# Experts in 56 tiles of 256 rows and then 23 tiles of 128 rows, in a retention and mixture-of-experts kernel

## The chip, the cores and the metric

The kernel runs on one core of a Trainium2 chip. The metric is the device time of one execution in microseconds (us). Each version is executed several times and the median is compared. A core has five engines that run their own instruction streams and wait for each other on semaphores: TensorE (PE in the profile, with its weight loads as PEld), VectorE (DVE), ScalarE (ACT), GpSimd (POOL) and SyncE (SP), which here issues most DMAs.

## The reference

8192 tokens (8 sequences of 1024) of 128 features, all in float32. The input is layer-normalised to `xn`. One branch is a retention layer with 16 heads (`s`), the other a mixture of 8 experts (`g`). The output is `x + s * silu(moe)`.

```python
logits = x_flat @ gate_w.T + gate_b
top_w, sel = jax.lax.top_k(logits, 2)
rw = jax.nn.softmax(top_w, axis=-1)
...
h = gelu(x_flat @ w1[e] + b1[e])      # 128 -> 512
y = h @ w2[e] + b2[e]                 # 512 -> 128
out = sum over the two chosen experts of rw * y
```

Each token is needed by two experts only, so 16384 rows go through an expert. How many rows each expert gets depends on the data.

## The kernel before

The work runs in four stages. **Normalisation and gate** (to about 60 us): the tokens are read in 16 groups of 512, normalised, transposed and multiplied with the gate. **Retention** (to about 318 us): 32 slots of 256 tokens, a software pipeline over all engines. **Experts** (about 320 to 597 us): 72 tiles. **Last stage** (to the end): the two results of each token are read back, added, put through silu, multiplied and stored.

While retention runs, POOL sorts the rows by expert. From the counts of rows per expert (`tot`) lines 380 to 389 work out how many tiles of 256 rows each expert needs (rounded up) and where its rows begin (`first`). Each expert is thus padded to a multiple of 256 rows; the sum can't exceed 72 tiles (`NET`, line 20), and all 72 are always run. Lines 391 to 398 list the tiles that may hold unused rows (the last one of each expert and those behind the last expert, 16 in all), and SP fills these with zeros through a loop that reads the list (lines 270 to 273). Lines 406 to 412 turn ranks into row numbers. Then POOL sends every row (128 features, then the destination, the code of the second expert and the two weights) with 128 indirect DMAs to its place in `xs_d` (lines 420 to 426). Once `routed` is set SP reads all experts' weights into `stagef` (lines 276 to 284).

In the expert stage SP loads for each tile its rows (line 295) and a copy of its expert's weights from `stagef` (line 300) into one of four buffers. For tile g:

- TensorE transposes the rows into one bank (`turn_rows`, line 1118), does layer 1 in four pieces of 128 hidden features (line 1128), and layer 2 as four accumulated products for each 128 rows (line 1137). In its stream the order is layer 1 of g+1, transposition of g+2, layer 2 of g (lines 1144 to 1150).
- ScalarE copies the transposed rows from the bank to `xT` (`turn_in`, line 604), which layer 1 waits for (semaphore `rows_T_kept`), and applies gelu with the bias (line 611).
- VectorE takes the four extra words of each row (line 836), derives weight and destination from them (lines 844 to 851), adds the bias of layer 2 (line 856) and multiplies by the weight (line 862).
- POOL sends the result rows to `y_d` by indirect DMA, 128 rows each (line 445), and in 16 of the turns adds a bias row to part of `s_all` (`add_beta`, line 451).

Every fp32 product of 128 x 128 stationary weights shows up in the trace as two matmul instructions; a transposition as one. The order on each engine is written out by hand; nothing is planned by a scheduler. The helper `turns` runs a body once with the number 0 and then in a loop of the hardware; what stands behind it is unrolled.

## Time and profile before

| | us |
|---|---|
| median of 3 runs (653.22 to 658.01) | 657.93 |
| the profiled execution | 653.47 |
| its span, from first to last instruction | 651.2 |
| PE busy | 534.4 (82%) |
| PEld busy | 465.7 (72%) |
| DVE busy | 432.1 (66%) |
| ACT busy | 332.2 (51%) |
| POOL busy | 330.6 (51%) |

The share of a busy engine is over the whole span, which is made of stages with different limits; a stage has to be read by itself. The page's list of DMAs has 578.0 KB for the weights of a tile and 132.0 KB for its rows. The results of a tile are 256 rows of 512 bytes, and a quarter of a 256.0 KB load of `x` falls to a tile in 64 of the 72.

### The profile page before, as it was taken

What the parts mean: (1) busy time and instruction counts of PE and PEld (TensorE: products, weight loads), DVE (VectorE), ACT (ScalarE), POOL (GpSimd) and SP (SyncE); (2) the same over time, 40 slices, a digit from 0 to 9 for tenths busy, and PEclk for the clock granted to TensorE, in tenths of its full rate; (3) what the DMA queues carried; (4) which work ended last, traced back from release to release, by engine and by line L of the source; (5) the groups of instructions that cost most, each with busy time, mean ns of one, the idle gap of its engine ahead of it and who ended that gap; (6) DMA issues with size and microseconds to landing.
All of it is one profiled execution on the core that took longest, in us unless ns stands there. A gap on an engine that the chain in (4) does not pass through costs nothing.

```text
span 651.2 us, 24494 instructions
## 1 busy us (share of the span) xinstructions
PE 534.4 (82%) x8812; PEld 465.7 (72%) x8812; DVE 432.1 (66%) x1312; ACT 332.2 (51%) x897; POOL 330.6 (51%) x367
## 2 busy tenths in 40 slices
PE   4766888789999998998689999999999999996000
PEld 4665656677777777776489999999999999995000
DVE  6658588699999999998425455455554554553576
ACT  5644555466665666666254545545545445443121
POOL 7530340777777777720026656665666555665000
PEclk9978899799999999999789999999999999999555
DMA  9500035932222222250037777777777777770897
GB/s 282 173 9 17 12 93 132 269 103 70 73 73 68 71 70 71 66 195 2 9 107 248 243 236 246 247 247 254 248 236 253 245 239 247 238 250 24 252 292 229
DMA packets 101730, 104.86 MB, mean 161 GB/s; under 512 B 13862, under 2 KB 87089, under 8 KB 101568
## 3 DMA queue, kind: packets, MB, share of 16 engines
q1 hardware_dynamic: 88672, 83.41, 41.0%
q0 software_dynamic: 8704, 17.06, 8.1%
q10 hardware_dynamic: 4320, 3.93, 1.8%
q8 instruction: 21, 0.34, 0.2%
q14 instruction: 13, 0.11, 0.1%
HBM read 34.16 MB, written 24.44 MB: 90 GB/s over the span
## 4 chain that ended last, share of the span: by engine, by line
PE 69%; ACT 8%; issue 7%; DVE 6%; DMA 6%; SPq 2%; POOL 1%; ACTq 0%; POOLq 0%; DVEq 0%
PE bank L1128 20%; PE bank L1137 20%; PE bank L996 6%; PE bank L1012 5%; ACT qz L494 4%; DMA work<-y_d 4%; PE bank L974 3%; PE bank L957 3%; PE bank L983 3%; PE bank L1031 3%; PE bank L1118 3%; ACT qk L488 2%; DMA xall<-in_x 2%; ACT sqr L529 1%; DVE bst L649 1%
## 5 line engine op out<-in xcount | busy, mean ns | idle before, releaser
L445 POOL DMA_INDIRECT y_d<-work,yi x144 | 140.4, 975 | 159.2 <-DVE work L862 127.5
L425 POOL DMA_INDIRECT xs_d<-work,posu x128 | 123.5, 965 | 57.0 <-issue 38.7
L1128 PE MATMUL bank<-work 128*128 128x256 f32 x576 | 139.2, 385 | 2.8 <-ACT work L611 2.4
L1137 PE MATMUL bank<-work 128*128 128x128 f32 x1152 | 141.0, 276 | 0.5 <-DVE work L856 0.5
L1137 PEld LDWEIGHTS bank<-work 128*128 128x128 f32 x1152 | 135.0, 193 | 0.8 <-DVE work L856 0.7
L856 DVE TENSOR_TENSOR work<-bank,work 128x256 f32<-128x256 f32 x72 | 30.6, 424 | 132.3 <-PE bank L1137 132.3
L1128 PEld LDWEIGHTS bank<-work 128*128 128x128 f32 x576 | 105.5, 193 | 15.2 <-issue 2.6
L611 ACT ACTIVATE work<-bank,work 128x256 f32<-128x256 f32 x288 | 112.8, 481 | 0.4 <-PE bank L1128 0.4
L604 ACT ACTIVATE work<-bank 128x256 f32<-128x256 f32 x72 | 27.7, 384 | 138.2 <-PE bank L1118 138.2
L494 ACT ACTIVATE qz<-bank,tab 128x256 f32<-128x256 f32 x128 | 50.3, 476 | 72.2 <-PE bank L983 72.2
L739 DVE TENSOR_TENSOR xall<-bank,tab 128x512 f32<-128x512 f32 x128 | 78.9, 675 | 0.0
L723 DVE RECIPROCAL rstd<-stdv 128x256 f32<-128x256 f32 x32 | 55.3, 1729 | 7.5 <-ACT stdv L541 7.5
L862 DVE TENSOR_TENSOR work<-work,weight 128x256 f32<-128x256 f32 x72 | 43.7, 608 | 2.5
L996 PE MATMUL bank<-qz,qk 32*64 32x128 f32 x2048 | 42.3, 285 | 0.0
L996 PEld LDWEIGHTS bank<-qz,qk 32*64 32x64 f32 x2048 | 33.9, 133 | 10.6 <-issue 10.0
L948 PE MATMUL bank<-wqk,xin 128*128 128x256 f32 x128 | 38.0, 421 | 4.1 <-DVE dst L696 4.1
L1012 PE MATMUL bank<-xall 128*32 128x64 f32 x2048 | 37.3, 224 | 3.2 <-issue 2.8
L514 ACT ACTIVATE xall<-vpl 64x128 f32<-64x128 f32 x128 | 39.1, 305 | 1.3 <-ACT vpl L503 0.2
L1012 PEld LDWEIGHTS bank<-xall 128*32 128x32 f32 x2048 | 31.9, 111 | 9.4 <-issue 9.4
L957 PE MATMUL bank<-wvc,xin 128*128 128x128 f32 x128 | 22.4, 299 | 12.1 <-ACT qk L488 12.0
L369 POOL TENSOR_SCALAR work<-xall,bmv,rstd 128x128 f32<-128x128 f32 x32 | 24.9, 791 | 13.2 <-issue 13.2
L631 ACT ACTIVATE work<-work 128x512 f32<-128x512 f32 x16 | 10.1, 630 | 42.1 <-DVE work L882 42.1
(139 smaller groups left out, 787.2 us busy)
## 6 DMA issues: line engine op xcount, KB each, us to landing
work<-stagef SPq DMA_DIRECT2D x72, 578.0 KB, 3.5
work<-xs_d SPq DMA_DIRECT2D x72, 132.0 KB, 3.1
xall<-in_x SPq DMA_DIRECT2D x32, 256.0 KB, 3.7
work<-y_d SPq DMA_DIRECT2D x32, 256.0 KB, 4.3
out<-work SPq DMA_DIRECT2D x16, 256.0 KB, 3.3
xin<-s_all ACTq DMA_DIRECT2D x30, 128.0 KB
y_d<-work,yi POOLq DMA_INDIRECT x144, 2.9
tab<-tables SPq DMA_DIRECT2D x1, 2242.0 KB, 9.9
```

Of the source, the lines that this page charges most:

```text
L425: eng.indirect_dma_start(xs_d, bass.IndirectOffsetOnAxis(ap=posu[:, t, k:k + 1], axis=0), xn[:, t, :], None).then_inc(sem(f"rows_sent{j % ...
L445: eng.indirect_dma_start(y_d, bass.IndirectOffsetOnAxis(ap=yi[:, b, s:s + 1], axis=0), yb[:, b, s, :], None, bounds_check=TOPK * TOK - 1, ...
L494: ins = eng.activation(qz[:, par, hh], BB[:, 0:2 * P], ACT.Identity, scale=T("hmask")[:, hh:hh + 1])
L611: eng.activation(hT[:, par, c], BS[c][:, par * ET:(par + 1) * ET], ACT.Gelu, bias=wb[:, b, FF + c:FF + c + 1]).then_inc(sem("hidden"), 1)
L723: eng.reciprocal(rstd[:], stdv[:]).then_inc(sem("gn_rstd"), 1)
L739: eng.tensor_tensor(prob[:, par, g].rearrange("p (b t) -> p b t", t=CH), BS[g][:].rearrange("p (b t) -> p b t", t=CH), causal, ALU.mult).t ...
L862: eng.tensor_tensor(yb[:, b], ya[:], weight[:, b].rearrange("p (s o) -> p s o", o=1).broadcast_to([P, ES, DM]), ALU.mult).then_inc(sem("we ...
L957: ins = mm(BB[:, a * DM:(a + 1) * DM], xin[:, par, a * P:(a + 1) * P], wvc[:], start=True, stop=True)
L996: ins = mm(BS[g][CH * pr:CH * pr + CH, c * 128:(c + 1) * 128], qk[f, par, 1, t], qz[f, par, pr::2, t], start=True, stop=True)
L1012: mm(BR[f, t], vexp[:, par, c, g].rearrange("p u w -> p (u w)")[:, 16 * u:16 * u + 32], prob[:, par, g, o:o + CH], start=(c == 0 and u == ...
L1128: mm(BS[c][:, par * ET:(par + 1) * ET], wb[:, b, c * P:(c + 1) * P], xT[:, par], start=True, stop=True).then_inc(sem("layer1"), 1)
L1137: ins = mm(bank[:, s * DM:(s + 1) * DM], hT[:, par, c, s * P:(s + 1) * P], wb[:, b, W1W + c * DM:W1W + (c + 1) * DM], start=(c == 0), stop ...
```

## The change

There are two kinds of tiles. The first 56 (`NFULL`) are full tiles of 256 rows and hold only whole groups of 256 rows of an expert. What is left of each expert is rounded up to 128 rows and goes to 23 half tiles of 128 rows (`NHALF`), which follow them. Both numbers are constants that fit any routing. The rows that pass TensorE are 56 x 256 + 23 x 128 = 17280 instead of 72 x 256 = 18432.

- **Zeroing.** Only half tiles can hold unused rows; all 23 are filled with zeros by 12 DMAs that don't wait for the routing.
- **Routing.** POOL computes two counts and two sums instead of one, and picks one of two shifts for each row. A row carries a fifth extra word: both experts' codes instead of one.
- **VectorE's row words.** The copy `mt` is gone. `take_meta` of tile g+2 does the comparison of both codes (one instruction), the destination, the two products and their sum; `finish` only makes the destination an integer.
- **Half tiles.** They are unrolled. TensorE has one transposition, four pieces of 128 columns and four products. ScalarE has four gelus of 128 columns. The copy of the transposed rows is not ScalarE's but VectorE's there (`turn_in(g)` in VectorE's block), behind `finish` of g-2 and `take_meta` of g. POOL has one indirect DMA. Weights are loaded for each half tile as for a full one.
- **The reload of x** is spread over 13 turns with up to five groups of 128 tokens instead of 16 with four.

```diff
-NET = -(-((TOK * TOPK + NE * (ET - 1)) // ET) // EB) * EB
-ROW = DM + 4
+NFULL = (TOK * TOPK - NE * (ET - 1)) // ET // EB * EB
+NHALF = (TOK * TOPK + NE * (P - 1)) // P - ES * NFULL
+NET = NFULL + NHALF
+NF4 = NFULL // EB
+ROW = DM + 5
 W1W, W2W = FF + FC, FF + DM
 WROW = W1W + W2W
 LG = 4
 LB = 4
 XB = 8
 SB = 8
+XT = 5
 NLN = NT // LG
-NZ = NE + NET - TOK * TOPK // ET
...
-            eng.wait_ge(sem("zero_tiles"), 1)
-            with eng.Fori(0, NZ) as j:
-                g = eng.value_load(zt[0:1, ds(j, 1)], min_val=0, max_val=NET + NZ - 1)
-                eng.dma_start(xs_d[ds(g * ET, ET), :].rearrange("(s p) d -> p s d", p=P), zero[:]).then_inc(sem("xs_zeroed"), 16)
+            for h in range(0, NHALF, ES):
+                rows = min(ES, NHALF - h)
+                eng.dma_start(xs_d[NFULL * ET + h * P:NFULL * ET + (h + rows) * P, :].rearrange("(s p) d -> p s d", p=P), zero[:, 0:rows]).then_inc(sem("xs_zeroed"), 16)
...
-            def tile_loads(i, b):
+            def tile_loads(i, b, s=ES):
                 g = EB * i + b
+                at = g * ET if s == ES else NFULL * ET + (g - NFULL) * P
                 if due(g - EB + 1):
                     eng.wait_ge(sem("rows_turned"), g - EB + 1)
-                    eng.wait_ge(sem("meta_kept"), g - EB + 1)
-                eng.dma_start(xr[:, b], xs_d[ds(g * ET, ET), :].rearrange("(s p) d -> p s d", p=P)).then_inc(sem(f"rows_read{b}"), 16)
+                    eng.wait_ge(sem("dest_row_kept"), g - EB + 1)
+                    eng.wait_ge(sem("weights_paired"), g - EB + 1)
+                eng.dma_start(xr[:, b, 0:s], xs_d[ds(at, s * P), :].rearrange("(s p) d -> p s d", p=P)).then_inc(sem(f"rows_read{b}"), 16)
                 e = eng.value_load(tmap[0:1, ds(g, 1)], min_val=0, max_val=NE - 1)
...
-            with eng.Fori(1, NLN + 1) as i:
+            with eng.Fori(1, NF4 - 1) as i:
                 for b in range(EB):
                     tile_loads(i, b)
-                eng.dma_start(by_tile_of(xall)[:, ds((i - 1) * LG, LG), :], by_tile(x)[:, ds((i - 1) * LG, LG), :]).then_inc(sem("x_again"), 16)
-            for i in range(NLN + 1, NET // EB):
-                for b in range(EB):
-                    tile_loads(i, b)
-
-
+                x_again((i - 1) * XT, XT)
             for b in range(EB):
-                for s in range(ES):
-                    eng.wait_ge(sem(f"results_sent{b}{s}"), 16 * NET // EB)
+                tile_loads(NF4 - 1, b)
+            x_again((NF4 - 2) * XT, NT - (NF4 - 2) * XT)
+            for g in range(NFULL, NET):
+                tile_loads(g // EB, g % EB, 1)
+
+
+            for b in range(EB):
+                eng.wait_ge(sem(f"results_sent{b}1"), 16 * NF4)
+                eng.wait_ge(sem(f"results_sent{b}0"), 16 * len(range(b, NET, EB)))
...
-            eng.tensor_copy(xn[:, :, DM + 1], mr2[:]).then_inc(sem("row_parts"), 1)
+            eng.tensor_copy(xn[:, :, DM + 1], mr[:]).then_inc(sem("row_parts"), 1)
+            eng.tensor_copy(xn[:, :, DM + 2], mr2[:]).then_inc(sem("row_parts"), 1)
...
+            def whole(to, a, size, up):
+                step(eng.tensor_scalar(to[:], a[:], 1.0 / size, up / size - 0.5 + 0.5 / size, ALU.mult, ALU.add))
+                step(eng.tensor_scalar(to[:], to[:], MAGIC, None, ALU.add))
+                step(eng.tensor_scalar(to[:], to[:], MAGIC, None, ALU.subtract))
+
+            def sum_below(to, a):
+                step(eng.tensor_tensor(tri[:], T("elt").rearrange("p (a b) -> p a b", b=NE),
+                                       a[:].rearrange("p (o e) -> p o e", o=1).broadcast_to([P, NE, NE]), ALU.mult))
+                step(eng.tensor_tensor(tri4[:], tri[:, :, 0:4], tri[:, :, 4:8], ALU.add))
+                step(eng.tensor_tensor(tri2[:], tri4[:, :, 0:2], tri4[:, :, 2:4], ALU.add))
+                step(eng.tensor_tensor(to[:], tri2[:, :, 0], tri2[:, :, 1], ALU.add))
+
+            whole(full, tot, ET, 0.0)
+            sum_below(full_before, full)
+            step(eng.tensor_tensor(full_upto[:], full_before[:], full[:], ALU.add))
+            step(eng.tensor_scalar(full_upto[:], full_upto[:], float(NFULL), None, ALU.min))
+            step(eng.tensor_scalar(full_before[:], full_before[:], float(NFULL), None, ALU.min))
+            step(eng.tensor_tensor(taken[:], full_upto[:], full_before[:], ALU.subtract))
+            step(eng.tensor_scalar(full_end[:], taken[:], float(ET), None, ALU.mult))
+            step(eng.tensor_tensor(rest[:], tot[:], full_end[:], ALU.subtract))
+            whole(half, rest, P, P - 1.0)
+            sum_below(half_before, half)
+            step(eng.tensor_tensor(half_upto[:], half_before[:], half[:], ALU.add))
+            step(eng.tensor_scalar(full_row[:], full_before[:], float(ET), None, ALU.mult))
+            step(eng.tensor_scalar(shift_row[:], half_before[:], float(P), float(NFULL * ET), ALU.mult, ALU.add))
+            step(eng.tensor_tensor(shift_row[:], shift_row[:], full_end[:], ALU.subtract))
+            step(eng.tensor_tensor(shift_row[:], shift_row[:], full_row[:], ALU.subtract))
...
-            step(eng.tensor_tensor(rank[:], rank[:], first[:].rearrange("p (o e) -> p o e", o=1).broadcast_to([P, NT, NE]), ALU.add))
+            every = lambda a: a[:].rearrange("p (o e) -> p o e", o=1).broadcast_to([P, NT, NE])
+            step(eng.tensor_tensor(ra[:], rank[:], every(full_end), ALU.subtract))
+            step(eng.tensor_scalar(ra[:], ra[:], 0.0, None, ALU.is_ge))
+            step(eng.tensor_tensor(ra[:], ra[:], every(shift_row), ALU.mult))
+            step(eng.tensor_tensor(rank[:], rank[:], every(full_row), ALU.add))
+            step(eng.tensor_tensor(rank[:], rank[:], ra[:], ALU.add))
...
+            for tiles, upto in ((slice(0, NFULL), full_upto), (slice(NFULL, NET), half_upto)):
+                count = tiles.stop - tiles.start
...
-            def give(g, b):
+            def give(g, b, count=ES):
...
-                for s in range(ES):
+                for s in range(count):
...
+            turns(eng, NF4, body)
+            for g in range(NFULL, NET):
+                give(g, g % EB, 1)
+                if g % EB == EB - 1 and g // EB < NLN:
+                    add_beta(g // EB)
...
-                    eng.activation(hT[:, par, c], BS[c][:, par * ET:(par + 1) * ET],
+                    eng.activation(hT[:, par, c, 0:rows], BS[c][:, par * ET:par * ET + rows],
...
-            turns(eng, NET // EB - 1, body)
-            body(NET // EB - 1, EB - 1)
+            turns(eng, NF4 - 1, body)
+            body(NF4 - 1, EB - 1)
+            for g in range(NFULL, NET):
+                gelu(g, g % 2, g % EB, P)
...
-            def take_meta(i, off):
+            def take_meta(i, off, s=ES):
                 g, b = EB * i + off, off % EB
                 eng.wait_ge(sem(f"rows_read{b}"), 16 * (i + off // EB + 1))
                 if due(g - EB + 1):
                     eng.wait_ge(sem("weighted"), g - EB + 1)
-                eng.tensor_copy(mt[:, b], xr[:, b, :, DM:ROW]).then_inc(sem("meta_kept"), 1)
-
-            def finish(i, b):
+                eng.tensor_scalar(chosen[:, b, 0:s], xr[:, b, 0:s, DM + 1:DM + 3], tmr[:, ds(g, 1)], None, ALU.is_equal).then_inc(sem("choice_marked"), 1)
+                eng.wait_ge(sem("choice_marked"), g + 1)
+                eng.scalar_tensor_tensor(dest_row[:, b, 0:s], chosen[:, b, 0:s, 1], float(TOK), xr[:, b, 0:s, DM], ALU.mult, ALU.add).then_inc(sem("dest_row_kept"), 1)
+                eng.tensor_tensor(wpair[:, b, 0:s], chosen[:, b, 0:s], xr[:, b, 0:s, DM + 3:ROW], ALU.mult).then_inc(sem("weights_paired"), 1)
+                eng.wait_ge(sem("weights_paired"), g + 1)
+                eng.tensor_tensor(weight[:, b, 0:s], wpair[:, b, 0:s, 0], wpair[:, b, 0:s, 1], ALU.add).then_inc(sem("weight_kept"), 1)
+
+            def finish(i, b, s=ES):
                 g = EB * i + b
-                for s in range(ES):
+                for k in range(s):
                     if due(16 * i):
-                        eng.wait_ge(sem(f"results_sent{b}{s}"), 16 * i)
...
+                eng.wait_ge(sem("dest_row_kept"), g + 1)
+                eng.tensor_scalar(yi[:, b, 0:s], dest_row[:, b, 0:s], float(TOPK * TOK), None, ALU.add).then_inc(sem("dest_kept"), 1)
                 eng.wait_ge(sem("layer2"), g + 1)
...
-                                  wb[:, b, W1W + FF:WROW].rearrange("p (o d) -> p o d", o=1).broadcast_to([P, ES, DM]),
+                eng.tensor_tensor(ya[:, 0:s], (BA, BB)[b % 2][:, 0:s * P].rearrange("p (s d) -> p s d", d=DM),
...
-                eng.tensor_tensor(yb[:, b], ya[:], weight[:, b].rearrange("p (s o) -> p s o", o=1).broadcast_to([P, ES, DM]), ALU.mult).then_inc(sem("weighted"), 1)
+                eng.tensor_tensor(yb[:, b, 0:s], ya[:, 0:s], weight[:, b, 0:s].rearrange("p (s o) -> p s o", o=1).broadcast_to([P, s, DM]), ALU.mult).then_inc(sem("weighted"), 1)
+
+            def turn_in(g):
+                eng.wait_ge(sem("rows_turned"), g + 1)
+                eng.wait_ge(sem("layer1"), FC * (g - 1))
+                eng.tensor_copy(xT[:, g % 2, 0:P], BST[:, 0:P]).then_inc(sem("rows_T_kept"), 1)
 
             eng.wait_ge(sem("tile_experts"), 2)
             take_meta(0, 0)
             take_meta(0, 1)
-            def body(i, more=EB):
+            def body(i):
                 for b in range(EB):
                     finish(i, b)
-                    if b < more:
-                        take_meta(i, b + 2)
-
-            turns(eng, NET // EB - 1, body)
-            body(NET // EB - 1, EB - 2)
+                    take_meta(i, b + 2)
+
+            turns(eng, NF4 - 1, body)
+            for g in range(NFULL - EB, NET):
+                finish(g // EB, g % EB, ES if g < NFULL else 1)
+                if g + 2 < NET:
+                    take_meta(g // EB, g % EB + 2, ES if g + 2 < NFULL else 1)
+                if NFULL <= g + 2 < NET:
+                    turn_in(g + 2)
 
...
-                for s in range(ES):
+                for s in range(count):
...
-                    mm(BS[c][:, par * ET:(par + 1) * ET], wb[:, b, c * P:(c + 1) * P], xT[:, par], start=True, stop=True).then_inc(sem("layer1"), 1)
...
+                    mm(BS[c][:, par * ET:par * ET + rows], wb[:, b, c * P:(c + 1) * P], xT[:, par, 0:rows], start=True, stop=True).then_inc(sem("layer1"), 1)
+
+            def layer2(i, b, count=ES):
...
-                for s in range(ES):
+                for s in range(count):
                     for c in range(FC):
...
-            def body(i, ahead=2 * EB):
+            def body(i):
                 for b in range(EB):
-                    if b + 1 < ahead:
-                        layer1(i, b + 1)
-                    if b + 2 < ahead:
-                        turn_rows(i, b + 2)
+                    layer1(i, b + 1)
+                    turn_rows(i, b + 2)
                     layer2(i, b)
 
-            turns(eng, NET // EB - 1, body)
-            body(NET // EB - 1, EB)
+            turns(eng, NF4 - 1, body)
+            for g in range(NFULL - EB, NET):
+                if g + 1 < NET:
+                    layer1(g // EB, g % EB + 1, ET if g + 1 < NFULL else P)
+                if g + 2 < NET:
+                    turn_rows(g // EB, g % EB + 2, ES if g + 2 < NFULL else 1)
+                layer2(g // EB, g % EB, ES if g < NFULL else 1)
```

## Rows read from the trace of the kernel before

**Rows 1.** Stretch 440 to 460 us: busy PE, PEld, DVE, ACT, POOL; PEclk, DMA share, GB/s.

```profile
440.00:460.00 20.00, 20.00 (x145) 18.73 (x144) 9.83 (x49) 10.56 (x30) 12.54 (x13) 1.00 0.77 252
```

**Rows 2.** Chain that ended last: start us, duration us, what.

```profile
353.81 1.79 PE bank L1137 x16
...
589.06 1.79 PE bank L1137 x16
```

**Rows 3.** Timeline, 443 to 447 us: start us, duration us, engine, line, operation, idle before.

```profile
443.05 0.38 PE L1118 MATMUL bank<-tab,work 128*128 128x128 f32 x2
...
443.26 1.95 PE L1137 MATMUL bank<-work 128*128 128x128 f32 x16
...
445.05 1.89 PE L1128 MATMUL bank<-work 128*128 128x256 f32 x8
445.25 0.42 DVE L856 TENSOR_TENSOR work<-bank,work 128x256 f32<-128x256 f32 x1 [1.90 <-PE bank L1137]
445.71 0.42 DVE L862 TENSOR_TENSOR work<-work,weight 128x256 f32<-128x256 f32 x1
...
446.05 0.17 DVE L836 COPY mt<-work 128x8 f32<-128x8 f32 x1
...
446.32 0.22 DVE L845 TENSOR_SCALAR chosen<-mt,tmr 128x2 f32<-128x2 f32 x1
...
446.57 0.17 DVE L847 TENSOR_SCALAR slot_row<-chosen 128x2 f32<-128x2 f32 x1
...
446.65 0.15 DVE L848 TENSOR_TENSOR wpair<-chosen,mt 128x4 f32<-128x4 f32 x1
...
446.84 0.16 DVE L850 TENSOR_TENSOR yi<-slot_row,mt 128x2 uint32<-128x2 f32 x1
```

**Rows 4.** Groups by form, 345 to 590 us: busy us, mean ns, idle before.

```profile
L611 ACT ACTIVATE work<-bank,work 128x256 f32<-128x256 f32 x262 | 102.5, 482 | 0.0
...
L451 POOL TENSOR_TENSOR s_all<-s_all,bwo 128x512 f32 x15 | 19.3, 1290 | 0.1
```

**Rows 5.** Timeline at 110 us: a larger VectorE operation.

```profile
110.36 0.68 DVE L710 TENSOR_TENSOR t<-bank,tab 128x512 f32<-128x512 f32 x1
```

**Rows 6.** Timeline at 594 us: a restart of TensorE behind VectorE.

```profile
594.40 0.42 DVE L856 TENSOR_TENSOR work<-bank,work 128x256 f32<-128x256 f32 x1 [1.49 <-PE bank L1137]
...
594.88 2.05 PE L1137 MATMUL bank<-work 128*128 128x128 f32 x16 [0.52 <-DVE work L856]
```

**Rows 7.** Line 862: durations in ns, least, median, most; first and last start.

```profile
L862 DVE TENSOR_TENSOR work<-work,weight x72: 424/424/1348, 333.7 to 597.4; 128x256 f32<-128x256 f32 x72
```

**Rows 8.** Timeline after 597 us: the last result rows and first loads behind them.

```profile
597.42 0.46 DVE L862 TENSOR_TENSOR work<-work,weight 128x256 f32<-128x256 f32 x1
...
602.26 4.79 SPq L327 DMA_DIRECT2D work<-y_d  x7
```

**Rows 9.** Timeline of POOL, 74 to 91 us: routing.

```profile
74.65 0.20 POOL L380 TENSOR_SCALAR tiles<-tot 128x8 f32<-128x8 f32 x1 [7.71 <-ACT tot L584]
...
79.61 0.19 POOL L398 CAST zt<-zcand 1x16 int32<-1x16 f32 x1
85.59 0.29 POOL L402 COPY work<-odds 128x64 f32<-128x64 f32 x1 [5.80 <-DVE odds L823]
...
90.49 1.28 POOL L408 TENSOR_TENSOR stagef<-stagef 128x512 f32<-128x512 f32 x1
```

**Rows 10.** Timeline, 112 to 119 us: first scatter, and a stop of TensorE.

```profile
112.05 1.46 POOL L425 DMA_INDIRECT xs_d<-work,posu  x1 [18.27 <-DMA xs_d<-zero]
...
118.14 1.09 PE L983 MATMUL bank<-tab,qf 128*128 128x128 f32 x4 [3.14 <-issue]
```

**Rows 11.** Stretches of 4 us, columns as in the first group.

```profile
312.00:316.00 4.00, 2.11 (x46) 1.37 (x38) 1.42 (x3) 1.52 (x4) 0.00 (x0) 1.00 0.02 4
316.00:320.00 4.00, 1.28 (x5) 0.99 (x5) 3.10 (x10) 0.38 (x1) 0.00 (x0) 0.77 0.00 0
320.00:324.00 4.00, 3.53 (x9) 2.59 (x10) 0.00 (x0) 0.38 (x1) 0.00 (x0) 0.50 0.13 34
```

More of the change, by code:

```diff
@@ L186, in moe_retention @@
         cnt = sb("cnt", [NT, NE]); cm = place(NT, NE)[0:NT]; tot = sb("tot", [P, NE])
-        tiles = sb("tiles", [P, NE]); first = sb("first", [P, NE]); last = sb("last", [P, NE])
+        full, full_before, full_upto, taken, rest, half, half_before, half_upto, full_row, full_end, shift_row = (
+            sb(n, [P, NE]) for n in ("full", "full_before", "full_upto", "taken", "rest", "half", "half_before", "half_upto", "full_row", "full_end", "shift_row"))
         tri = sb("tri", [P, NE, NE])
@@ L385, in _ @@
-            step(eng.tensor_tensor(tri4[:], tri[:, :, 0:4], tri[:, :, 4:8], ALU.add))
-            step(eng.tensor_tensor(tri2[:], tri4[:, :, 0:2], tri4[:, :, 2:4], ALU.add))
-            step(eng.tensor_tensor(first[:], tri2[:, :, 0], tri2[:, :, 1], ALU.add))
-            step(eng.tensor_tensor(last[:], first[:], tiles[:], ALU.add))
-            step(eng.tensor_scalar(first[:], first[:], float(ET), None, ALU.mult))
-            step(eng.tensor_scalar(zcand[:, 0:NE], last[0:1, :], 1.0, None, ALU.subtract))
@@ L454, in _ @@
             eng.wait_ge(sem("s_kept"), NPAIR)
-            def body(i, more=True):
+            def body(i):
                 for b in range(EB):
                     give(EB * i + b, b)
-                if more:
-                    add_beta(i)
-            turns(eng, NLN, body)
-            for i in range(NLN, NET // EB):
-                body(i, False)
+                add_beta(i)
+            turns(eng, NF4, body)
[3 more added lines that the diff above has]
+                    add_beta(g // EB)
         @block.scalar
@@ L604, in turn_in, with gelu @@
                 eng.activation(xT[:, par], BST[:, 0:256], ACT.Copy).then_inc(sem("rows_T_kept"), 1)
-            def gelu(g, par, b):
+            def gelu(g, par, b, rows=ET):
                 if due(g - 1):
```

57 lines of the change are left out of this document (18 added, 39 removed).

## The prediction

> **What bounds the kernel now.** I read the stretches first: where TensorE is busy all the time, at full clock, the stage is TensorE's. In the expert stage it is busy 20.00 of 20 us with the granted clock at 1.00, VectorE about half, the DMA engines 0.77 [rows 1]. Then the chain of waits, for the pace: one entry of layer 2 for each tile, the same 1.79 us each time. From the first row to the last lie 63 tiles, so a tile takes (589.06 - 353.81) / 63 = 3.734 us [rows 2]. Third, the timeline of one tile, for what fills it: layer 2 starts at 443.26 and layer 1 follows at 445.05, 1.79 us for 16 instructions, 0.112 each; two transpositions take 443.26 - 443.05 = 0.21, or 0.105 each; what is left of 3.734 is layer 1, 1.73 for 8 instructions of 256 columns [rows 3]. Nothing waits in that sum. The stage is 72 x 3.734 = 268.9 us, the largest part of the span, and it goes by the number of columns that pass TensorE.
>
> On its face the change takes 16 full tiles away and adds 23 half ones. By columns that is 8 full tiles' worth less 3.5 of padding: a gain of 4.5 x 3.734 = 16.8 us. The question is whether a half tile costs half.
>
> **The change, part by part.**
>
> *TensorE's own work in a half tile.* Layer 1 becomes 8 instructions of 128 columns, the form that layer 2 has now, at 0.112; one transposition 0.105; layer 2 has 8 at 0.112. Together 0.90 + 0.105 + 0.90 = 1.90 us. 23 of them are 43.7.
>
> *The moved copy.* This decides it. Now ScalarE copies the transposed rows while TensorE is in layer 2. In the half stage the copy for tile g+2 stands in VectorE's stream behind finish(g), and finish(g) waits for layer 2 of g. TensorE's next work after layer 2 of g is layer 1 of g+2, which waits for this very copy. So TensorE stands still from the end of layer 2 of g until VectorE has gone through everything queued in between, once for each half tile. Nothing covers it: the next layer 2 and the next transposition are queued behind that layer 1. The steps, from the end of the last matmul:
>
> - The bias addition starts 0.04 later (443.26 + 1.95 = 445.21 to 445.25) [rows 3]. Its length: 128x256 takes 0.42, 128x512 takes 0.68 [rows 3, 5], so 0.26 for 256 columns more, and 128 columns take 0.42 - 0.13 = 0.29. The multiplication waits for it and starts 0.04 behind its end (445.71 against 445.25 + 0.42) [rows 3]: 0.33.
> - The multiplication, 0.29 long; what follows without a wait starts 0.08 before its end (446.05 against 445.71 + 0.42) [rows 3]: 0.21.
> - take_meta(g+2): the comparison as line 845, 0.25 until a dependent one starts (446.32 to 446.57); the destination 0.08 until an independent one starts (446.57 to 446.65); the product 0.19 until a dependent one starts (446.65 to 446.84); the sum 0.08 until the copy starts [rows 3]. Together 0.60.
> - The copy of 128x128 out of the bank, 0.30, and 0.06 until TensorE starts (594.40 + 0.42 = 594.82 to 594.88) [rows 6].
>
> That is 0.04 + 0.33 + 0.21 + 0.60 + 0.36 = 1.54 us. TensorE also pays for stopping: the last matmul of a burst ends 1.95 - 1.79 = 0.16 after its share of a stream [rows 3], and a burst that restarts behind VectorE lasts 2.05 instead of 1.95 [rows 6], 0.10 more. A stop costs 1.80. A half tile then takes 1.90 + 1.80 = 3.70 us, as much as a full one, and there are 23 of them for 16 full ones. The first two stops lie behind full tiles 54 and 55, where the two VectorE operations are 0.13 longer each: 0.5 in all.
>
> Expert stage: 56 x 3.734 + 23 x 3.70 + 0.5 = 209.1 + 85.1 + 0.5 = 294.7, against 268.9: **25.8 us more**.
>
> The bounds of a stop are wide, since no row shows that chain. Below: no cost of restarting and small operations that overlap as independent ones do, 1.3. Above: the multiplication has a longest case of 1.35 instead of 0.42 [rows 7], which I take for one beside POOL's addition of the bias row (1.29 us, in 15 of these tiles [rows 4]). Only two such additions are left in the half stage, so it is 0.9 twice, 1 us in the sum with an allowance for one miss; if POOL's sending of result rows lengthened the small operations by 0.5 for every tile, a stop would be 2.3. Between 1.3 and 2.3, 23 stops are 11 us less or 12 more than taken. I take 1.80 as it is put together from the nearest rows.
>
> *ScalarE in half tiles.* Four gelus of 0.48 or less [rows 4] in 3.70 us, on rows whose layer 1 ran a period earlier, so nothing. *DMAs in half tiles.* 578 KB of weights, 66 of rows, 64 of results in 3.70 us are 191 GB/s, under the 252 that the full tiles run at [rows 1]; nothing, and if the stops were gone this would be next (below). *VectorE in full tiles* has fewer instructions beside a busy TensorE: nothing, and a cost only if its 9.83 us of 20 [rows 1] doubled. *The reload of x* is 13 loads, 12 of them a quarter larger, beside a DMA share of 0.77: nothing. *Unrolled half tiles.* No row shows what fetching them costs; TensorE does stop for nothing that the trace shows in unrolled retention slots, once for 3.14 [rows 10]. In the half stage a fetch would partly fall into the stops. I take 0 to 4 and put 1 in.
>
> *Routing on POOL.* 17 instructions take 79.61 + 0.19 - 74.65 = 5.15, 0.30 each; 25 take 7.6, and POOL waited 5.80 behind them for VectorE [rows 9], which covers the 2.4 more. Four more instructions of 128x512 behind that, 1.34 each with their wait (1.28 long [rows 9]), set `routed` 5.4 later. But the scatter no longer waits 18.27 for zeros [rows 10], so it starts and ends about 13 earlier. Retention doesn't read it, and the first expert tile waits for retention: nothing gained, nothing lost.
>
> *Zeroing and staging in retention.* The zeros leave the stretch in which the retention slots run late, and the load of the experts' weights moves some 8 us ahead. TensorE's unexplained stop of 3.14 [rows 10] falls in that load. It may go, stay, or meet another slot. Bounds -5 and +3, the stop and its restart either way; I take -1.
>
> *The end.* Now the last multiplication starts at 597.42 and the first load of results at 602.26, 4.84 later, with two tiles' sendings queued [rows 8]. With one sending for each tile one of the last drops out. Half that distance at most: I take -1.5.
>
> **The sum.** 25.8 + 1 + 1 - 1 - 1.5 = +25.3 us against the profiled execution, a span of 651.2 + 25.3 = 676.5 and a time of 653.5 + 25.3 = 678.8. The median of before lies 4.5 over that execution, with single runs at 653.2 and 658.0, so the changed kernel's median may be anywhere from 679 to 683. I say 680.
>
> **A rule weighed against the rows.** The new stops are gaps of 1.8 us in 3.7. In the rows the clock stayed at 1.00 while TensorE was busy 2.11 of 4 us, and came down to 0.77 and 0.50 only behind a stretch with 1.28 of 4 [rows 11]. The half stage would have 2.1 of 3.7, nearer the first. Against that stands the Trainium skill, TensorE: Matmul & The Clock Gate, section "A second HAM failure mode: psum-queue depth-cycling": an engine that idles briefly between groups of matmuls can make its clock swing between the levels again and again. It would turn the forecast below into rival two.
>
> **The rivals.**
>
> 1. *The half tiles are not held up; faster.* If VectorE's copy came while TensorE still had work, the next bound would be the DMA engines: a full tile keeps them 0.77 x 3.734 = 2.88 us for 252 x 3.734 = 941 KB [rows 1], a half tile's 708 KB would be 2.2 us, over TensorE's 1.90. 209.1 + 23 x 2.2 = 259.7, a gain of 9.2, with the other terms about 643 to 649. Its point of decision: the stop must be under 0.8 us for the whole to come out even (23 x (1.9 + s) + 209.1 = 268.9 gives s = 0.70). Against it speaks that the order in the two streams is fixed and no instruction of the chain can be left out. 0.06.
> 2. *The clock comes down in the half stage.* At 1.2 GHz 1.90 becomes 3.80: 23 x 1.9 = 44 us more, about 724; if it swings, half of that, 702. For it: gaps in every tile; against it: the 4 us at 2.11 with the clock at 1.00 [rows 11]. 0.10.
> 3. *The stop is short but real*, 0.5 to 1.1 us: within 1% of before, 651 to 664. It needs VectorE to run those seven steps in half the time of the rows. 0.04.
> 4. The change doesn't do what it says: loop counts are constants, so no routing can make it shorter or longer. Left out.
>
> **How the numbers follow.** The forecast has 0.80, with a range of its own of 667 to 693 from the bounds of a stop. With part of rival two the range is 665 to 697. About 1% (6.6 us) is what a measurement of this kernel can tell from no change. Faster by more: 0.06; within: 0.04; slower: 0.80 + 0.10 = 0.90.
>
> **What would show it.** Right: from about 530 us on, TensorE busy near 55 to 60% in stretches of 20 us, its layer 1 of half tiles idle before it with the release by VectorE's copy, 23 times, about 1.5 to 1.8 each; 23 periods of 3.7; the granted clock at 1.00. Full tiles still 3.734. The scatter starts near 99 instead of 112, and the first expert tile at about the same time as before. Wrong: periods near 2 (the copy isn't late), or near 5.5 with a clock of 0.5; releases by DMA; a full tile that isn't 3.734.

## The result and the profile after

The changed kernel takes 681.86 us (median of 4 runs, 680.7 to 682.8), the kernel before 657.13 in the same comparison. The ratio is 1.0412 with an interval of 1.0362 to 1.0462: slower, by 24.7 us of medians. The profiled execution took 682.8 with a span of 680.9, which is 29.7 above the span of before; the two figures differ by 5 because the profiled execution of before lies 3.7 below its median and that of the changed kernel 0.9 above.

The stretches of the changed kernel, with the columns of [rows 1]:

```profile
440.00:460.00 20.00, 20.00 (x143) 18.65 (x142) 10.07 (x41) 9.86 (x27) 12.19 (x13) 1.00 0.77 255
...
540.00:560.00 20.00, 12.64 (x68) 11.67 (x67) 6.80 (x32) 5.30 (x16) 6.16 (x6) 0.69 0.42 148
...
580.00:600.00 20.00, 11.22 (x88) 10.27 (x89) 8.02 (x48) 5.71 (x20) 5.28 (x6) 1.00 0.52 182
```

In the full tiles TensorE is as busy as in [rows 1]. From 540 us on, in the half tiles, it is busy 56 to 63%, and no other engine takes its place: each one of them has fallen too, and so has the share of the DMA engines. That is what a chain of waits looks like. (In the second row here the clock is at 0.69 for reasons told below, and TensorE's work takes longer there.) The list of waits (who waited for whom, us in total, times, longest) says which:

```profile
DVE work L881 <- PE bank L1171: 166.0, 79, 13.7
...
PE bank L1162 <- DVE work L892: 36.5, 23, 2.5
```

TensorE's layer 1 (line 1162 now) waited 23 times, 36.5 us in all, for VectorE's copy (line 892). Such a wait is called a stop here. In the same list VectorE waits for TensorE's layer 2. Each waits for the other, in turn. One turn of it in the timeline:

```profile
572.35 0.29 DVE L881 TENSOR_TENSOR work<-bank,work 128x128 f32<-128x128 f32 x1 [2.19 <-PE bank L1171]
572.68 0.29 DVE L887 TENSOR_TENSOR work<-work,weight 128x128 f32<-128x128 f32 x1
...
572.89 0.22 DVE L863 TENSOR_SCALAR chosen<-work,tmr 128x2 f32<-128x2 f32 x1
573.14 0.16 DVE L865 SCALAR_TENSOR_TENSOR dest_row<-chosen,work 128x1 f32<-128x1 f32 x1
573.22 0.15 DVE L866 TENSOR_TENSOR wpair<-chosen,work 128x2 f32<-128x2 f32 x1
573.41 0.16 DVE L868 TENSOR_TENSOR weight<-wpair 128x1 f32<-128x1 f32 x1
...
573.49 0.29 DVE L892 COPY work<-bank 128x128 f32<-128x128 f32 x1
...
573.83 1.16 PE L1162 MATMUL bank<-work 128*128 128x128 f32 x8 [1.52 <-DVE work L892]
...
574.83 0.27 PE L1152 MATMUL bank<-tab,work 128*128 128x128 f32 x1
...
574.94 1.06 PE L1171 MATMUL bank<-work 128*128 128x128 f32 x8
576.03 0.29 DVE L881 TENSOR_TENSOR work<-bank,work 128x128 f32<-128x128 f32 x1 [2.19 <-PE bank L1171]
```

The bias addition starts when layer 2 has ended, the copy starts 1.14 us later behind six instructions, and layer 1 starts 0.34 after that. From one bias addition to the next are 576.03 - 572.35 = 3.68 us. The full tiles keep their pace; in the chain that ended last, one entry of layer 2 per tile, with 50 tiles between these two, at (530.20 - 343.49) / 50 = 3.734 as in [rows 2]:

```profile
343.49 1.79 PE bank L1171 x16
...
530.20 1.79 PE bank L1171 x16
```

The expert stage is measured here from its first bias addition to its last. Before, that is 333.23 to 596.96, 263.7 us; after, 334.11 to 628.97, 294.9. The stage grew by 31.1 us, it begins 0.9 later, and what follows it shrank by 2.3: together 29.7.

Not all half tiles took 3.68. The third to the fifth did not; the timeline of the changed kernel there, and then its stretches of 4 us with the columns of [rows 11]:

```profile
544.63 1.28 POOL L475 TENSOR_TENSOR s_all<-s_all,bwo 128x512 f32 x1
544.77 1.30 DVE L887 TENSOR_TENSOR work<-work,weight 128x128 f32<-128x128 f32 x1
...
546.93 1.40 PE L1162 MATMUL bank<-work 128*128 128x128 f32 x8 [2.52 <-DVE work L892]
...
551.77 2.08 PE L1162 MATMUL bank<-work 128*128 128x128 f32 x8 [1.51 <-DVE work L892]
...
557.28 2.08 PE L1162 MATMUL bank<-work 128*128 128x128 f32 x8 [1.52 <-DVE work L892]
...
562.80 1.16 PE L1162 MATMUL bank<-work 128*128 128x128 f32 x8 [1.52 <-DVE work L892]
```

```profile
540.00:544.00 4.00, 2.20 (x20) 2.01 (x19) 1.65 (x8) 1.14 (x4) 1.32 (x2) 1.00 0.50 176
544.00:548.00 4.00, 1.48 (x12) 1.29 (x11) 2.39 (x8) 0.48 (x2) 2.84 (x3) 0.96 0.59 205
548.00:552.00 4.00, 2.48 (x12) 2.19 (x12) 1.38 (x8) 0.74 (x3) 0.05 (x1) 0.50 0.05 17
```

POOL's addition of the bias row (line 475) overlaps VectorE's multiplication (line 887), which takes 1.30 us instead of 0.29. The stop behind it is 2.52 instead of 1.52. Then the granted clock is at 0.50 in the stretches, that is 1.2 GHz. The three turns behind the long stop, from one start of layer 1 to the next, take 4.84, 5.51 and 5.52 us. Over 3.68 they cost 1.16 + 1.83 + 1.84 = 4.8 for the clock, and the long stop itself 1.0.

### The profile page after: what moved, and what is told of

The parts are those of the page before. It is cut to its first block, busy times and chain, and to the rows that moved or that the text cites. A ratio compares the mean times of both kernels' runs of the same rounds, so it can differ in the third digit from the quotient of the medians.

```text
span 680.9 us, 23992 instructions
## 1 busy us (share of the span) xinstructions
PE 530.7 (78%) x8787; PEld 460.2 (68%) x8787; DVE 430.3 (63%) x1240; ACT 329.9 (48%) x909; POOL 331.0 (49%) x372
## 4 chain that ended last, share of the span: by engine, by line
PE 65%; DVE 11%; issue 8%; ACT 7%; DMA 6%; SPq 2%; POOL 0%; ACTq 0%; DVEq 0%; POOLq 0%
PE bank L1162 19%; PE bank L1171 18%; PE bank L1030 6%; PE bank L1046 5%; DMA work<-y_d 4%; PE bank L1008 3%; ACT qz L519 3%; PE bank L991 3%; PE bank L1017 3%; PE bank L1065 3%; PE bank L1152 2%; ACT qk L513 2%; DMA xall<-in_x 2%; PE bank L982 1%; DVE work L881 1%
## 5 line engine op out<-in xcount | busy, mean ns | idle before, releaser
L469 POOL DMA_INDIRECT y_d<-work,yi x135 | 131.6, 975 | 209.3 <-DVE work L887 177.2
L1162 PE MATMUL bank<-work 128*128 128x256 f32 (+1 forms) x632 | 137.6, 362 | 39.3 <-DVE work L892 36.5
L636 ACT ACTIVATE work<-bank,work 128x256 f32<-128x256 f32 (+1 forms) x316 | 114.8, 448 | 66.3 <-PE bank L1162 66.0
L1162 PEld LDWEIGHTS bank<-work 128*128 128x128 f32 x632 | 106.4, 197 | 53.9 <-DVE work L892 41.2
L1171 PE MATMUL bank<-work 128*128 128x128 f32 x1080 | 136.7, 279 | 0.4 <-DVE work L881 0.4
L881 DVE TENSOR_TENSOR work<-bank,work 128x256 f32<-128x256 f32 (+1 forms) x79 | 30.5, 386 | 166.0 <-PE bank L1171 166.0
L1171 PEld LDWEIGHTS bank<-work 128*128 128x128 f32 x1080 | 130.0, 196 | 0.6 <-DVE work L881 0.6
L629 ACT ACTIVATE work<-bank 128x256 f32<-128x256 f32 x56 | 21.5, 384 | 108.0 <-PE bank L1152 108.0
L887 DVE TENSOR_TENSOR work<-work,weight 128x256 f32<-128x256 f32 (+1 forms) x79 | 42.3, 535 | 2.7
L982 PE MATMUL bank<-wqk,xin 128*128 128x256 f32 x128 | 39.8, 437 | 4.7 <-DVE dst L723 4.5
L982 PEld LDWEIGHTS bank<-wqk,xin 128*128 128x128 f32 x128 | 23.7, 206 | 9.6 <-issue 4.9
```

The lines of the kernel that those rows point to most:

```text
L469: eng.indirect_dma_start(y_d, bass.IndirectOffsetOnAxis(ap=yi[:, b, s:s + 1], axis=0), yb[:, b, s, :], None, bounds_check=TOPK * TOK - 1, ...
L636: eng.activation(hT[:, par, c, 0:rows], BS[c][:, par * ET:par * ET + rows], ACT.Gelu, bias=wb[:, b, FF + c:FF + c + 1]).then_inc(sem("hidd ...
L982: ins = mm(BA[:, a * 256:(a + 1) * 256], xin[:, par, a * P:(a + 1) * P], wqk[:].rearrange("p k d -> p (k d)"), start=True, stop=True)
L1162: mm(BS[c][:, par * ET:par * ET + rows], wb[:, b, c * P:(c + 1) * P], xT[:, par, 0:rows], start=True, stop=True).then_inc(sem("layer1"), 1)
L1171: ins = mm(bank[:, s * DM:(s + 1) * DM], hT[:, par, c, s * P:(s + 1) * P], wb[:, b, W1W + c * DM:W1W + (c + 1) * DM], start=(c == 0), stop ...
```

## The experiments

Each edit is against the changed kernel unless it says otherwise. The runs were timed in three comparisons after that of the result, each beside the kernel before: the first four kernels below with it at 655.07 us, the next four at 656.01, the last two at 656.57. The changed kernel's 681.86 is of the comparison above, where before was at 657.13, so a difference of 2 us between comparisons tells nothing.

**The copy ahead of take_meta.**

```diff
                 finish(g // EB, g % EB, ES if g < NFULL else 1)
+                if NFULL <= g + 2 < NET:
+                    turn_in(g + 2)
                 if g + 2 < NET:
                     take_meta(g // EB, g % EB + 2, ES if g + 2 < NFULL else 1)
-                if NFULL <= g + 2 < NET:
-                    turn_in(g + 2)
```

> In the half stage VectorE's copy of the transposed rows stands ahead of take_meta of the same tile instead of behind it; everything else is the changed kernel. Theory (every instruction between layer 2 and the copy is paid by TensorE): the stop shrinks by the comparison, the destination, the product and the sum, 573.49 - 572.89 = 0.60 us in the changed kernel's timeline, so the period of a half tile falls from 3.68 to 3.08 and the time by 23 x 0.60 = 14 us, to about 668. Rival (the stop is something else that ends at the same time, a transfer or the rows of the next tile): the copy runs earlier, but layer 1 waits as before, and the time stays at 682.

Measured: 666.39 us (663.24 to 668.44), 15.5 below the changed kernel; 1.0172 of before (1.0116 to 1.0229). The stops in TensorE's timeline:

```profile
548.66 1.16 PE L1162 MATMUL bank<-work 128*128 128x128 f32 x8 [2.53 <-DVE work L892]
...
551.73 1.16 PE L1162 MATMUL bank<-work 128*128 128x128 f32 x8 [0.91 <-DVE work L892]
...
554.80 1.16 PE L1162 MATMUL bank<-work 128*128 128x128 f32 x8 [0.91 <-DVE work L892]
```

The stop fell by 1.52 - 0.91 = 0.61 and the turn to 3.07. The four small instructions are paid by TensorE one for one; the rival is out. From the first to the last layer 1 of the half tiles are 610.55 - 539.72 = 70.8 us against 625.34 - 537.40 = 87.9: 17.1 less, more than the 14 expected, as the 4.8 for the clock are gone too. The first row is of use below: the same stop of 2.53 as in the changed kernel, but shorter ones around it, and the clock stayed at 1.00.

**The copy ahead of finish.**

```diff
+                if NFULL <= g + 2 < NET:
+                    turn_in(g + 2)
                 finish(g // EB, g % EB, ES if g < NFULL else 1)
...
-                if NFULL <= g + 2 < NET:
-                    turn_in(g + 2)
```

> In the half stage VectorE's copy of the transposed rows of g+2 stands ahead of finish(g), so it runs while TensorE is in layer 2 of g; everything else is the changed kernel. Theory: the stop is gone and a half tile takes TensorE's 1.90 us or, if the DMA engines bind, about 2.2; 23 x (3.68 - 2.2) = 34 us or 23 x (3.68 - 1.90) = 41 us less, and the low clock in the half stage (some 5 us) goes as well: 682 - 39 to 682 - 46, 636 to 643. Rival (a half tile costs a full one for another reason, such as its weights): the period stays above 3 us and the time above 670.

Measured: 647.42 us (645.77 to 651.49, 9 runs), 34.4 below the changed kernel and 0.9905 of before (0.9873 to 0.9937). The place of one instruction of 0.29 us in VectorE's stream is the whole loss, and more. The expected 636 to 643 was missed by 4: a turn takes (589.64 - 535.53) / 22 = 2.46 us, from the first and the last start of layer 1, not 2.2 or 1.90. A stretch of this kernel, and three rows of its timeline:

```profile
560.00:580.00 20.00, 16.45 (x136) 15.42 (x136) 12.38 (x63) 9.12 (x32) 9.04 (x9) 1.00 0.84 295
```

```profile
572.37 1.13 PE L1162 MATMUL bank<-work 128*128 128x128 f32 x8 [0.41 <-issue]
...
573.64 0.29 DVE L892 COPY work<-bank 128x128 f32<-128x128 f32 x1 [0.43 <-PE bank L1152]
...
574.74 1.13 PE L1162 MATMUL bank<-work 128*128 128x128 f32 x8 [0.24 <-issue]
```

TensorE still pauses ahead of layer 1, most times without a releaser that the profile shows, while the copy is early (it waited for the copy twice, 1.2 us in all). The DMA engines are at 0.84 and move 295 GB/s. What sets the 2.46 is taken up with the part of the weights below.

**The copy on ScalarE.**

```diff
-            body(NF4 - 1, EB - 1)
+            for g in range(NFULL - EB, NFULL):
+                turn_in(g + 1, (g + 1) % 2, ET if g + 1 < NFULL else P)
+                gelu(g, g % 2, g % EB)
             for g in range(NFULL, NET):
+                if g + 1 < NET:
+                    turn_in(g + 1, (g + 1) % 2, P)
                 gelu(g, g % 2, g % EB, P)
```

> In the half stage the copy is ScalarE's again, ahead of the gelus of the tile before, as in full tiles; VectorE has none. Theory: the same as with the copy ahead of finish on VectorE, since only its place behind layer 2 costs: 636 to 643, within 2 us of that kernel. Rival: if ScalarE's own work (1.14 us of gelu and 0.3 of copy for a half tile of 1.9) then holds layer 1 up, it is some us slower than the copy on VectorE.

Measured: 647.35 us (646.76 to 647.9), within 0.1 of the copy ahead of finish. Which engine copies makes no difference; where the copy stands behind layer 2 does. The rival is out.

**Two additions of the bias row moved away** (`add_beta(NF4)` and `add_beta(NF4 + 1)` ahead of POOL's loop, and none in the half tiles).

> POOL's two additions of the bias row that fall into the half stage are done at the start of the expert stage instead; everything else is the changed kernel. Theory: one of them stretches VectorE's multiplication from 0.29 to 1.30 us, so one stop of TensorE is 2.52 us long, and the granted clock falls to 0.50 right behind it for two to three half tiles (5.51 us each instead of 3.68). Without it the clock stays at 1.00 in the half stage and the time falls by 1.0 + 2 x 1.83 + about 1 = 5 to 6 us, to 676. Rival (the clock falls at some point anyway, because half tiles keep TensorE only 60% busy): only 1 us less, and a stretch with a clock of 0.5 stands somewhere in the half stage.

Measured: 680.84 us (680.07 to 683.89), within the noise of the changed kernel. In its timeline the third stop is still 2.53 us, and the two turns behind it take 556.18 - 551.42 = 4.76 and 5.06 us at the low clock:

```profile
549.12 1.28 POOL L475 TENSOR_TENSOR s_all<-s_all,bwo 128x512 f32 x1
549.26 1.30 DVE L887 TENSOR_TENSOR work<-work,weight 128x128 f32<-128x128 f32 x1
...
551.42 1.32 PE L1162 MATMUL bank<-work 128*128 128x128 f32 x8 [2.53 <-DVE work L892]
...
556.18 2.08 PE L1162 MATMUL bank<-work 128*128 128x128 f32 x8 [1.52 <-DVE work L892]
```

The edit missed its target, so the run decides nothing between theory and rival. The addition that collides is the one behind tile 55, which POOL reaches while the first half tiles run. Here the low clock cost 4.76 + 5.06 - 2 x 3.68 = 2.5 us, not 4.8.

**Three additions moved away.**

```diff
-            turns(eng, NF4, body)
-            for g in range(NFULL, NET):
-                give(g, g % EB, 1)
-                if g % EB == EB - 1 and g // EB < NLN:
-                    add_beta(g // EB)
+            for i in range(NF4 - 1, NLN):
+                add_beta(i)
+            turns(eng, NF4 - 1, body)
+            for g in range(NFULL - EB, NET):
+                give(g, g % EB, ES if g < NFULL else 1)
```

> The last run moved the two additions of the bias row behind tiles 59 and 63, but the one that stretched VectorE's multiplication in the third stop was the one behind tile 55, the last of the loop. Here all three (13, 14 and 15) are done at the start of the expert stage, so none runs from tile 52 on. Theory: the 2.5 us stop becomes 1.5, the granted clock stays at 1.00 in the whole half stage, and the time falls by 1.0 + about 4.8 = 5 to 6 us against the changed kernel, to 676. Rival: the clock falls anyway; then only 1 us.

Measured: 677.81 us (676.93 to 679.85), 4.0 less than the changed kernel. The two ratios to before overlap, 1.0327 (1.0244 to 1.041) and 1.0412 (1.0362 to 1.0462), so the size of the gain rests on the traces. Every stop from the third half tile on is 1.52 us, and the granted clock is 1.00 in the whole half stage:

```profile
538.14 1.16 PE L1162 MATMUL bank<-work 128*128 128x128 f32 x8 [1.78 <-DVE work L892]
...
546.67 1.16 PE L1162 MATMUL bank<-work 128*128 128x128 f32 x8 [1.52 <-DVE work L892]
```

The stage takes 334.86 to 623.89, 289.0 us, 5.8 less than in the changed kernel, which is 4.8 + 1.0. So in that profiled execution one instruction of POOL cost 5.8 us, mostly through the clock. How long the clock stays low differs: in the kernel with two additions moved, and in the one with the late load below, it cost 2.5, with the longer stop 3.5. The 4.0 of the medians lies between.

**The load of all experts' weights held back**, in the changed kernel and in the kernel before:

```diff
             eng.wait_ge(sem("routed"), 1)
+            eng.wait_ge(sem("s_kept"), 8)
             eng.dma_start(stage[:, :, 0:FF], w1.rearrange("e d f -> d e f")).then_inc(sem("staged"), 16)
```

> The changed kernel with SP's load of all experts' weights held back until eight slots of retention are done (near 150 us instead of 99). Theory: TensorE's stop without a releaser near 105 us (4.34 us in the changed kernel) is a fetch of its unrolled instructions that shares the DMA engines with this load; without the load it is near 1.1 to 1.4, as the one at 95 us that has no load beside it, and the stretch of low clock behind it goes: 3 + 2 to 3 = 5 to 6 us less, 676. Rival (the stop is not the load's): no change.

> The kernel before with the same delay of the load. Theory: its stops without a releaser are 1.35, 1.47 and 3.14 us; the last one, which falls in the load, shrinks to about 1.4 and the low clock behind it goes (2.1 us for layer projections that take 1.1): 3 to 4 us less. Rival: no change.

Measured: 673.24 us (669.84 to 677.4) against 681.86, and 649.45 (643.95 to 651.89) for the kernel before, 0.991 of it (0.9871 to 0.9948); in a later comparison 649.61, 0.9885 (0.9853 to 0.9917). The stops of TensorE without a releaser, first in the changed kernel, then with the load held back:

```profile
108.74 0.43 PE L1046 MATMUL bank<-xall 128*32 128x64 f32 x6 [4.34 <-issue]
```

```profile
94.50 0.87 PE L1047 MATMUL bank<-xall 128*32 128x64 f32 x47 [1.35 <-issue]
...
103.80 0.31 PE L1047 MATMUL bank<-xall 128*32 128x64 f32 x6 [1.19 <-issue]
...
113.39 0.63 PE L1018 MATMUL bank<-tab,qf 128*128 128x128 f32 x4 [1.07 <-issue]
```

The stop at the same six instructions is 1.19 instead of 4.34. In the traces of the six other kernels with the changed tiles and the early load it is 3.82 to 4.34, and with the late load in the last kernel below 1.47. So the load lengthens it. In the kernel before, the stop of 3.14 [rows 10] is 0.84 and the two ahead of it stay, at 1.63 and 1.47. That these stops are fetches of unrolled instructions fits their place, and no run here shows it. The gains of 8.6 and 6.6 are larger than the 5 to 6 and 3 to 4 expected; the retention stage ends at different times in executions of the same code, so the size isn't settled.

**Part of the weights.** Against the kernel with the copy ahead of finish:

```diff
+                w = WROW if s == ES else W1W
-                eng.dma_start(wb[:, b], stage[:, ds(e, 1), :].rearrange("p o w -> p (o w)")).then_inc(sem(f"expert_weights{b}"), 16)
+                eng.dma_start(wb[:, b, 0:w], stage[:, ds(e, 1), 0:w].rearrange("p o w -> p (o w)")).then_inc(sem(f"expert_weights{b}"), 16)
```

> The kernel with VectorE's copy ahead of finish, in which a half tile loads only the first 516 of 1156 words of its expert's weights (layer 1 and its bias; layer 2 then works on what an earlier tile left in the buffer). With all weights the half tiles took 2.46 us each, with the DMA engines at 0.84 and TensorE idle for up to 1.1 us ahead of layer 1. Theory (the arrival of the weights binds once the stop is gone): the period falls to TensorE's 1.90 to 2.0 us, 23 x 0.5 = 12 us less than with all weights, 636. Rival (the bound is VectorE, POOL or the chain of waits): the period stays near 2.46 and the time at 647.

This kernel leaves out layer 2's weights of the half tiles, so it can only tell times. Measured: 644.36 us (642.42 to 646.51), 3.1 less instead of 12. The ratios to before, 0.982 (0.9736 to 0.9904) and 0.9905 (0.9873 to 0.9937), overlap, but the traces agree: the stage is 254.9 us (336.16 to 591.02) against 259.1 (334.19 to 593.24). A stretch of this kernel, and rows of TensorE's timeline in it:

```profile
560.00:580.00 20.00, 17.27 (x151) 16.79 (x149) 13.74 (x71) 10.29 (x36) 9.88 (x11) 1.00 0.56 180
```

```profile
563.64 1.13 PE L1163 MATMUL bank<-work 128*128 128x128 f32 x8 [2.02 <-issue]
...
565.61 1.06 PE L1163 MATMUL bank<-work 128*128 128x128 f32 x8
...
573.20 1.06 PE L1163 MATMUL bank<-work 128*128 128x128 f32 x8
```

Four turns in a row, 565.61 to 573.20, take 1.90 us each, TensorE's own work to the hundredth. But they stand behind a pause of 2.02 us, which follows another multiplication stretched by POOL (1.71 us), and the mean is (587.42 - 537.49) / 22 = 2.27. So neither side was right.

A third explanation stands in the traces: SyncE, whose stream issues the loads of every tile. For each it issues the rows (line 297, 0.53 us), reads the number of the tile's expert (line 298) and issues the weights (line 302, here 303), one behind the other. Its instructions from 540 to 585 us, first in the kernel with the copy ahead of finish, then in this one (count, then least, median and most in ns, then first and last start):

```profile
L298 SPq TENSOR_LOAD <-tmap x19: 501/850/932, 540.3 to 584.7; - x19
L302 SPq DMA_DIRECT2D work<-stagef x18: 492/496/497, 541.6 to 583.5; - x18
...
L298 SPq TENSOR_LOAD <-tmap x20: 264/542/725, 539.5 to 583.4; - x20
L303 SPq DMA_DIRECT2D work<-stagef x20: 492/496/935, 541.1 to 584.4; - x20
```

From one issue of weights to the next are (583.5 - 541.6) / 17 = 2.46 us in the first kernel and (584.4 - 541.1) / 19 = 2.28 in the second, the same as TensorE's turns of 2.46 and 2.27. In these 45 us SyncE waited for another engine only 1.7 and 1.1 us in all; in the changed kernel it waited 20.8. And in the first kernel no layer 1 starts less than 3.26 us behind the issue of its weights; in the kernel with the copy on ScalarE such a load lands 3.2 to 4.3 us behind its issue, median 3.5. So the traces say that the half tiles without the stop come at the pace of SyncE's own instructions: rows, read and weights are 0.53 + 0.85 + 0.50 of the 2.46 us, the rest small instructions and gaps. Fewer weights would then help by the shorter read, 0.54 us instead of 0.85. No run with a shorter stream on SyncE tests this.

**All three edits together** (copy ahead of finish, three additions moved, late load), timed beside the kernel before with the late load.

> The changed kernel with VectorE's copy ahead of finish in the half stage, the last three additions of the bias row at the start of the expert stage, and the load of the experts' weights held back until eight slots of retention are done. Theory: the gains stand in different places and add up: 34.4 us measured for the copy, 8.6 for the load, and 1 to 2 for the additions (the copy ahead of finish has already taken the low clock's share of theirs): 682 - 45 = 637, faster than the kernel before with the late load (649) by 12. Rival: with half tiles bound by the arrival of weights the moved additions bring nothing, and POOL's three additions at the start delay the first sendings: 640.

> The kernel before with the late load again, timed beside the last kernel. Theory: 649 to 650, as before; what is left between the two is the gain of the half tiles alone.

Measured: 642.83 us (639.61 to 645.44), 0.9781 of the kernel before (0.9747 to 0.9816), and 6.8 below the kernel before with the late load (649.61, 647.12 to 651.27). It is faster than both. The sum of 637 was missed: against the copy ahead of finish alone, timed in another comparison, it is 4.6 less. The stage takes 259.5 us (329.44 to 588.90), no less than without the moved additions (259.1), so no gain from these shows once the stop is gone, as it would be if SyncE sets the pace (its issues of weights are again 2.5 us apart in most turns). The gain is the earlier start of the stage (329.44 against 334.19). Put beside 263.7 before, half tiles without the stop save about 4 us, where 56 full and 23 half tiles at TensorE's pace would save 16.

## Why the prediction was right, and by which steps

- **The moved copy.** Right in place and size. A stop of 1.54 us was taken from the end of the last matmul to the start of layer 1; the timeline has 573.83 - 572.35 = 1.48 from the start of the bias addition, and 1.52 of idle on TensorE. The turn was put at 3.70 and is 3.68. The pieces agree: 0.33 to the multiplication (572.35 to 572.68), 0.21 to the comparison (to 572.89), 0.60 to the copy (to 573.49), 0.34 to layer 1 where 0.36 was taken. The two longer stops behind the full tiles are 1.78 and 1.80, 0.27 over the others, for 0.5 in all as taken. The edits that shorten (0.61) and remove the stop confirm it.
- **TensorE's own 1.90 us** was right: the part-weights kernel runs four turns at exactly that.
- **The clock.** It was put as a rival for the whole half stage, at 0.10. It fell once, for two to three turns, and rose again while the stops went on at 1.52 us. The prediction priced the whole stage at 44 us and a swing at half of that; measured are 2.5 to 4.8. The Trainium skill, TensorE: Matmul & The Clock Gate, section "A second HAM failure mode: psum-queue depth-cycling", says that short idles between groups of matmuls make the clock swing; for stops of 1.52 us alone the trace does not agree, as the kernel with three additions moved kept 1.00 through the whole half stage with them. With one of 2.52 among them the clock fell and came back once, which is less than a repeated swing. [rows 11] were also read loosely: the 0.77 stands in the stretch with 1.28 us of work itself and not behind it, as 0.96 does in the stretch with 1.48 us here.
- **The collision with POOL.** The term was mis-sized. The sum had 1 us for one stretched multiplication (1.0, right); the low clock that followed (4.8 in the profiled execution, 2.5 in two others) wasn't in it. The step also said that only two additions are left in the half stage; a third one, of the last full tiles, runs there, and it is the one that collided.
- **Unrolled half tiles**, 1 us: nothing of the kind is seen in the half stage. The 25.8 of the expert stage, 0.4 less for turns at 3.68, plus 5.8 makes 31.2, and 31.1 was measured.
- **The DMA engines as the next bound.** The rival gave 2.2 us for a half tile without the stop; measured 2.46, and a gain of 4.7 us in the stage where 9.2 was worked out. The rival had no term for SyncE, whose issues are 2.46 apart there. Its point of decision was put at 0.8 us of stop where its own sum gives 0.70; the 0.56 of that kernel lies under both.
- **Routing on POOL.** Right: it had 2.73 us to spare before VectorE (5.80 in [rows 9]), and `routed` came near 99.7, with the first scatter at 100.36 against 112.05 [rows 10]. The expert stage didn't wait for it.

```profile
85.38 0.30 POOL L419 COPY work<-odds 128x64 f32<-128x64 f32 x1 [2.73 <-DVE odds L850]
...
100.36 1.21 POOL L447 DMA_INDIRECT xs_d<-work,posu  x1 [0.71 <-POOL posu L434]
```

- **Zeroing and staging**, -1 us: the wrong way, though inside its bounds. The load moved ahead and met another slot, with a stop of 4.34 instead of 3.14, and the expert stage began 0.9 later. That 0.9 is not settled by one execution each: with the same code up to there, other kernels' stages began at 334.19, 334.86, 336.16 and 338.6.
- **The end**, -1.5: measured -2.3. From the last multiplication to the first load are 3.47 us now against 4.84 in [rows 8], 1.4 less; the rest lies in the last stage.

```profile
629.30 0.29 DVE L887 TENSOR_TENSOR work<-work,weight 128x128 f32<-128x128 f32 x1
...
632.77 1.49 SPq L334 DMA_DIRECT2D work<-y_d  x3
```

The total of 680 against 681.86 is closer than its terms, and that is in part luck. Between the two profiled executions the sum of 25.3 missed the measured 29.7 by 4.4: the stage was 3.3 more than taken (31.1 against 25.8 + 1 + 1), the work before it 1.9 more, the end 0.8 less. The medians differ by only 24.7, as the profiled execution of before lies below its median.

## What to carry to other kernels

When a step is given to another engine, read the position in that engine's stream as well as its duration: a 0.29 us copy queued behind work that waits for TensorE made TensorE wait 1.5 us 23 times, and cost 34 us, with the low clock that came of it. Smaller tiles save only what scales with them; the weights of a tile, the latency of a turn and every in-order chain come once per tile, so count tiles as well as rows. The engine that issues the loads has such a chain too: by the traces, half tiles without the stop came at 2.46 us because SyncE issued one tile's loads in 2.46. When a kernel has such a stop in each turn, look for what can lengthen a single one, since the clock may answer for several turns.

## What was unexpected of the hardware

A VectorE multiplication of 128x128 with both operands in SBUF took 1.30 us instead of 0.29 where POOL's addition of 128x512 overlapped it, and 1.71 and 1.91 in two other kernels, where a sending of POOL's stood ahead of the addition; the addition kept its 1.28 to 1.30. It ended about when POOL's addition did. The same collision stands in the kernel before in full tiles, where TensorE was busy all the time and nothing was lost:

```profile
408.19 1.29 POOL L451 TENSOR_TENSOR s_all<-s_all,bwo 128x512 f32 x1
...
408.53 1.24 DVE L862 TENSOR_TENSOR work<-work,weight 128x256 f32<-128x256 f32 x1
```

And what the granted clock did went with the neighbours of a stop: one of 2.52 us behind stops of 1.8 and ahead of stops of 1.52 came with 0.50 for two to three turns, in the changed kernel and in two of the experiments; one of 2.53 behind stops of 1.2 and ahead of stops of 0.91 left it at 1.00. What lies between was not measured.
